# A graph network kernel: counted pieces leave PSUM through ScalarE as bf16, VectorE adds them in SBUF and makes one source one-hot

### Which function is being tuned?

```python
h = relu(layernorm(x)); x = x + gcn3(h, edges)            # three GCN convolutions, with degree norms
h = relu(layernorm(x)); x = x + attention_gru(h, edges, edge_attr_16)
# gcn_conv: agg[dst] += h[src] * dinv[src] * dinv[dst], then the self loop and a bias
# attention_gru: softmax of an edge score by source, weighted sum of targets, then a GRU
```

### What was edited?

ScalarE makes only the second source one-hot (one Abs and one Relu of 128 columns). VectorE makes the first with a comparison, ahead of its two target one-hots. ScalarE copies each counted piece from PSUM to one of two bf16 buffers, in its program between the Abs of pair i and the Relu of pair i - 1; the piece it copies there is that of pair i - 2. VectorE adds the bf16 buffer to the window, three steps behind its one-hots in place of two. TensorE reuses a bank when its copy is made.

```diff
-    R = 4
+    R, EV, EVR, AD = 4, 2, 2, 3
...
-    apart = count_mem("src_apart", [P, R, 2, P], F16)
+    apart = count_mem("src_apart", [P, R, P], F16)
+    piece = count_mem("counted_piece", [P, EVR, HC], BF16)
...
                 if i < NP:
                     if i == 0:
                         act.wait_ge(indexed, 1)
-                    for j in range(2):
-                        last = nc.scalar.activation(apart[:, i % R, j, :], keep["iota"][:, 0:P], ACT.Abs,
-                                                    bias=lo_s[:, j, i:i + 1], scale=-1.0)
-                    last.then_inc(apart_ready, 1)
+                    nc.scalar.activation(apart[:, i % R, :], keep["iota"][:, 0:P], ACT.Abs,
+                                         bias=lo_s[:, 1, i:i + 1], scale=-1.0).then_inc(apart_ready, 1)
+                if EV <= i < NP + EV:
+                    n = i - EV
+                    act.wait_ge(counted, n + 1)
+                    if n >= EVR:
+                        act.wait_ge(added, n - EVR + 1)
+                    nc.scalar.activation(piece[:, n % EVR, :], ps_c[n % R][:], ACT.Copy).then_inc(taken, 1)
                 if 1 <= i <= NP:
                     act.wait_ge(apart_ready, i)
                     if i > R:
                         act.wait_ge(counted, i - R)
-                    nc.scalar.activation(src_hot[:, (i - 1) % R, :, :], apart[:, (i - 1) % R, :, :], ACT.Relu,
+                    nc.scalar.activation(src_hot[:, (i - 1) % R, 1, :], apart[:, (i - 1) % R, :], ACT.Relu,
                                          bias=1.0, scale=-1.0).then_inc(src_hots, 1)
...
                 pe.wait_ge(src_hots, i + 1)
                 pe.wait_ge(dst_hots, i + 1)
                 if i >= R:
-                    pe.wait_ge(added, i - R + 1)
+                    pe.wait_ge(taken, i - R + 1)
...
-            for i in range(NP + 2):
-                if i >= 2 and (i - 2) % (2 * LOADED) == 0:
-                    at = load(win_i, (i - 2) // 2)
+            for i in range(NP + AD):
+                if i >= AD and (i - AD) % (2 * LOADED) == 0:
+                    at = load(win_i, (i - AD) // 2)
                 if i < NP:
                     if i >= R:
                         v.wait_ge(counted, i - R + 1)
+                    nc.vector.tensor_scalar(src_hot[:, i % R, 0, :], keep["iota"][:, 0:P], lo_s[:, 0, i:i + 1], None, ALU.is_equal)
                     for j in range(2):
                         last = nc.vector.tensor_scalar(dst_hot[:, i % R, j, :], keep["iota"][:, 0:HC], idx_s[:, j, i:i + 1], None, ALU.is_equal)
                     last.then_inc(dst_hots, 1)
-                if i >= 2:
-                    v.wait_ge(counted, i - 1)
-                    if i >= 3:
-                        v.wait_ge(added, i - 2)
-                    win = columns[:, :, bass.ds(window_of(i - 2), W)]
-                    nc.vector.tensor_tensor(win, win, ps_c[(i - 2) % R][:].rearrange("p (b c) -> p b c", c=W), ALU.add).then_inc(added, 1)
+                if i >= AD:
+                    n = i - AD
+                    v.wait_ge(taken, n + 1)
+                    if n >= 1:
+                        v.wait_ge(added, n)
+                    win = columns[:, :, bass.ds(window_of(n), W)]
+                    nc.vector.tensor_tensor(win, win, piece[:, n % EVR, :].rearrange("p (b c) -> p b c", c=W), ALU.add).then_inc(added, 1)
```

More of the change, by code:

```diff
@@ L257, in front @@
     dst_hot = count_mem("dst_hot", [P, R, 2, HC], BF16)
-    apart = count_mem("src_apart", [P, R, 2, P], F16)
+    apart = count_mem("src_apart", [P, R, P], F16)
+    piece = count_mem("counted_piece", [P, EVR, HC], BF16)
     WIDE = 2
     far_now, at_w = count_mem("far_now", [P, 2, NP]), count_mem("far_windows", [P, WIDE])
-    indexed, apart_ready, src_hots, dst_hots, counted, added, steps = (
-        sem(n) for n in ("edges_indexed", "src_apart_ready", "src_hots", "dst_hots", "pair_counted", "pair_added", "mid_vsteps"))
+    indexed, apart_ready, src_hots, dst_hots, counted, taken, added, steps = (
+        sem(n) for n in ("edges_indexed", "src_apart_ready", "src_hots", "dst_hots", "pair_counted", "piece_taken", "pair_added", "mid_vsteps"))
     far_hots, far_counted, far_added, far_steps, far_columns = (
@@ L768, in _ @@
                 key_i = spare[:, T:2 * T].bitcast(I32).rearrange("p (j r) -> p j r", j=2)
-                now = [apart[:].rearrange("p r j c -> p (r j c)").bitcast(F32)[:, 0:T].rearrange("p (j r) -> p j r", j=2), far_now[:]]
+                now = [piece[:].rearrange("p r c -> p (r c)").bitcast(F32)[:, 0:T].rearrange("p (j r) -> p j r", j=2), far_now[:]]
                 key = far
```

### What does the profiler show before the change?

One profiled execution on the slowest core, in us unless ns is written; L12 is line 12 of the kernel. 1 busy time (PEld: TensorE's weight loads), 2 busy tenths in 40 slices (PEclk: granted clock), 3 DMA queues, 4 the chain that ended last, 5 costly groups with the idle time before them and its releaser, 6 DMA issues. The chain is left out here.

```text
span 1319.9 us, 33529 instructions
## 1 busy us (share of the span) xinstructions
PE 1016.6 (77%) x9033; PEld 714.1 (54%) x9033; DVE 1107.4 (84%) x5312; ACT 836.7 (63%) x2640; POOL 862.7 (65%) x899
## 2 busy tenths in 40 slices
PE   1247675676678989899798889888887988988873
PEld 0101010011058889888576668666776866766752
DVE  8969997999976767666569988999989799899857
ACT  5648684767630000012379987989879799798743
POOL 1077777577777777576177777777777777777510
PEclk9855555656558989899569985999879599698755
DMA  9001000000010000012355554555555455555201
GB/s 321 1 22 23 18 22 18 18 18 22 17 28 19 23 19 19 17 45 73 111 152 154 149 144 130 154 143 148 145 141 149 132 151 149 137 154 145 68 0 25
DMA packets 98994, 113.01 MB, mean 86 GB/s; under 512 B 27873, under 2 KB 82940, under 8 KB 98812
## 3 DMA queue, kind: packets, MB, share of 16 engines
q0 software_dynamic: 35584, 56.95, 16.3%
q1 hardware_dynamic: 61436, 45.59, 13.0%
q10 hardware_dynamic: 1792, 8.36, 1.5%
HBM read 89.23 MB, written 21.58 MB: 84 GB/s over the span
## 5 line engine op out<-in xcount | busy, mean ns | idle before, releaser
L426 POOL DMA_INDIRECT edge_records<-record_ring,row_i x416 | 407.1, 979 | 209.8 <-issue 124.1
L1071 POOL DMA_INDIRECT row_ring<-target_rows,rec_ring x464 | 447.0, 963 | 143.0 <-issue 125.0
L361 PE MATMUL ps_counts<-dst_hot,src_hot 128*128 128x500 bf16 x416 | 192.1, 575 | 125.2 <-ACT src_hot L491 50.3
L361 PEld LDWEIGHTS ps_counts<-dst_hot,src_hot 128*128 128x128 bf16 x416 | 28.1, 105 | 288.7 <-ACT src_hot L491 214.2
L1166 ACT ACTIVATE by_src<-neg,score 128x128 f32<-128x128 bf16 x464 | 160.0, 393 | 27.2 <-DVE hidden_relu L1235 23.8
L1134 PE MATMUL ps_sum<-row_ring,edge_weight 128*128 128x65 f32 x928 | 170.5, 313 | 0.4
L1158 ACT ACTIVATE turn<-ps_turn 128x512 bf16<-128x512 bf16 x232 | 138.0, 595 | 44.9 <-PE ps_turn L1100 43.2
L1109 PE MATMUL ps_hid<-parts_of_pair,turn 128*128 128x145 bf16 x1392 | 165.1, 249 | 0.2
L745 DVE TENSOR_SCALAR dst_hot<-iota_cols,column_in_window 128x500 bf16<-128x500 f16 x416 | 149.5, 400 | 17.4 <-issue 17.4
L1152 ACT ACTIVATE edge_weight<-by_src,shift 128x128 f32<-128x128 f32 x464 | 157.6, 387 | 0.0
L1218 DVE TENSOR_TENSOR hidden_sum<-ps_hid,row_ring 128x290 f32<-128x290 f32 x232 | 105.3, 454 | 55.0 <-PE ps_hid L1111 36.8
(11 more groups left out here) (255 smaller groups left out, 2178.4 us busy)
## 6 DMA issues: line engine op xcount, KB each, us to landing
parts_of_pair<-source_rows SPq DMA_DIRECT2D x232, 108.8 KB
edge_records<-pad_records ACTq DMA_DIRECT2D x8, 986.0 KB, 12.4
rec_ring<-edge_records SPq DMA_DIRECT2D x58, 136.0 KB
row_ring<-target_rows,rec_ring POOLq DMA_INDIRECT x464
edge_records<-record_ring,row_i POOLq DMA_INDIRECT x416
attr_ring<-in_attr SPq DMA_DIRECT2D x26, 112.0 KB
source_rows<-adjacency SPq DMA_DIRECT2D x25, 108.8 KB
target_rows<-adjacency SPq DMA_DIRECT2D x25, 104.5 KB
```

Of the source, the lines that this page charges most:

```text
L361: last = nc.tensor.matmul(ps_c[s][:], src_hot[:, s, j, :], dst_hot[:, s, j, :], start=(j == 0), stop=(j == 1))
L426: pool.indirect_dma_start(table[:, :], bass.IndirectOffsetOnAxis(ap=row_i[:, t:t + 1], axis=0), ring[:, j % SLOTS, k, :], None).then_inc(s ...
L1071: pool.indirect_dma_start(rows[:, t, :], None, qtable[:, :], bass.IndirectOffsetOnAxis(ap=rec[:, t, 0:1].bitcast(I32), axis=0)).then_inc(g ...
```

### What were the times without the change?

| what | value |
|---|---|
| time, median of 3 (lowest, highest) | 1323.38 us (1322.9, 1323.86) |
| the profiled execution's own time, and its span | 1322.51 us, 1319.9 us |
| busy over the span: TensorE, VectorE, ScalarE, GpSimd | 77%, 84%, 63%, 65% |
| first counting matmul, first matmul of the degrees after it | 73.90 us, 368.8 us |
| busy from 280 to 340 us (60 us): VectorE, ScalarE, TensorE | 58.06, 42.53, 42.06 us |
| granted TensorE clock from 280 to 340 us, as a share of 2.4 GHz | 0.56 |
| VectorE's add of a counted piece, 128x500 | 208 times, 665 ns |
| first and last record write of GpSimd | 66.2 us, 621.0 us |
| GpSimd idle before its first instruction of the attention stage (at 652.24 us) | 30.2 us |

### Did it help?

Run time went up by 8.2%.

The changed kernel took 1431.32 us (median of 4 runs, 1431.01 to 1431.91), the kernel before 1323.14 us beside it. The ratio is 1.0822, with a 95% interval of 1.0804 to 1.0841: 8% slower, 108 us.

The account below looks back on a forecast made before the run. It took a ScalarE-TensorE ring to bound the counting stage: 208 x 2.05 = 426 us plus some 12 us for register loads, against 295 us, 143 us more. Forecast 1464 us, range 1405 to 1490, slower 0.95.

Parts of the forecast that it names:

- ScalarE is tied into a ring of Relu, matmuls, copy: Counting stage: ScalarE's in-order copy precedes the next Relu, so no two pairs overlap between ScalarE and TensorE; 2.05 us a pair.
- The ring is 2.05 us a pair: Counting-stage turn: 1.12 us weight load to ScalarE's release, 0.48 copy to successor, 0.40 Relu result, 0.05 last handover.
- The other two terms, 0.48 and 0.05 us: Within a counting-stage turn: 0.48 us from PSUM copy start to its successor, and 0.05 us estimated for the last handover.
- The clock stays near its low level: TensorE in the counting stage gets sparser, clock already near low at 0.56: 2.05 us a pair nearly throughout, 1.64 if high.
- Some 12 us for register loads: Counting stage: two register loads, which VectorE has less lead to hide, add some 12 us to the 426 us.
- Nothing later gives it back: After the counting stage: convolutions wait for the whole matrix and GpSimd's record writes shift along, so all 143 us remain.
- Before, VectorE alone sets the pace: Counting stage before the change: VectorE takes 1.27 us from add to add, 0.58 the add and 0.69 two target one-hots.
- If the ring does not bind, 1302 us: Counting-stage alternative: VectorE stays the limit with a 0.33 us bf16 add, 1.17 us a pair, 21 us less; faster 0.04.

### Why was the prediction right in the cause and 33 us too high?

The main cause of the slowdown is the order of two instructions in ScalarE's program. The copy of piece n waits for count n and stands ahead of the Relu that count n + 1 needs, so TensorE and ScalarE take turns and no two pairs overlap: 1.89 us a pair where it was 1.27, over 208 pairs. With only these two swapped the kernel fell from 1431.3 to 1319.3 us, the time of the kernel before. The copy and the moved one-hot are no loss in themselves: with the Relu ahead of the copy and half of GpSimd's record writes left out the time was 1268.6 us, against 1306.8 us for the kernel before with the same writes left out. The time of 1431 us lies in the range of 1405 to 1490 us, below the forecast of 1464 us.

- "ScalarE is tied into a ring of Relu, matmuls, copy": right. Besides the swap, leaving out one of the two matmuls of each pair took 0.41 us off each turn and 80 us off the time, though TensorE was idle for nearly half of it.
- "The ring is 2.05 us a pair": too long, and this is the step that missed. It measured 1.89 us. The Relu was taken as 0.40 us from a row of 256 columns, while the changed kernel's has 128 and takes 0.30; with both one-hots back on ScalarE the Relu is 0.41 us again and the ring 2.00 us. From the weight load to ScalarE's release it took 1.06 us, not 1.12; the forecast used the first pair of the run, and why that was longer was not tested. The other two terms, 0.48 and 0.05 us, held. Times 208, the 0.16 us are 33 us, all but 2 of the 35 us by which the forecast rise of 143 us passed the measured 108. (That rise on the 1323 us of before makes 1466 us; the forecast of 1464 us is 2 us less than its own sum.)
- "The clock stays near its low level": right, 0.50 from 100 to 460 us, against 0.56 in the stretch of before. By an estimate it carries much of the loss. A matmul pair took 1.02 us in the ring, where some pairs of the kernel before took 0.58 us. With 0.58 in place of 1.02 a turn would be 1.45 us, and 208 turns and the 12 us of waits about 314 us, in place of the measured 404.8 us (before: 294.9 us). No run held the clock up in the ring, but with one matmul of each pair left out, at a turn of 1.48 us, the stage took 322.3 us. So the order makes the ring, and the low clock, by this estimate, most of its excess length; swapping the two instructions took away both, as the clock of the stage then was 0.69.
- "Some 12 us for register loads": right. ScalarE waited 12.1 us for VectorE there.
- "Nothing later gives it back": right, the stage grew by 109.9 us and the span by 109.3. Record writes come in batches that the stage releases, and GpSimd's idle time before the attention stage stayed at 30 us.
- "Before, VectorE alone sets the pace": this missed, without effect on the sum. The pace of 1.27 us was VectorE's 1.10 us of work plus a stall of 0.16 us while GpSimd wrote records; with half of these writes left out the kernel before took 1306.8 us. That is why the source one-hot, moved to VectorE without the copy, cost about 4 us and not the 33 us that 0.16 us a pair would make: it filled the stall.
- "If the ring does not bind, 1302 us": with the Relu ahead of the copy the kernel took 1319 us. VectorE was faster than the 1.17 us assumed, 1.03 us a pair, but GpSimd's record writes then became the limit: ScalarE and VectorE waited 36.6 and 21.2 us for free record slots, and the convolutions began at 392.8 us (before: 392.1 us). With half of the writes left out as well, the time fell to 1268.6 us. This path had no term for GpSimd, whose waits for records in the stage of before were 17.2 us in all.

### What carries over to other kernels?

When an engine gets a new instruction that waits for another engine, look at what stands behind it in the same program: if that releases the other engine, the two are in a ring, and the pace is the sum of all lengths in it, however idle each engine is. Putting the instruction that releases the other engine ahead of the one that waits for it cost nothing here. Before trusting a gain on the limiting engine, find the next one: here a side task on GpSimd had 17 us to spare in a stage of 295 us, and it took back the gain: with half of its writes left out in both, the kernel with copy, one-hot and better order was 38 us faster than the kernel before, and with all of them no faster.

### What did the runs show of the hardware?

**VectorE and GpSimd can hold each other up.** In the kernel before with half of the record writes, VectorE's two target one-hot comparisons took 0.52 us from the engine while GpSimd was idle and 0.68 us while it wrote. The other way round, GpSimd's writes stretched when VectorE was dense. This is GpSimd's busy time from 100 to 340 us, for the kernel with the Relu ahead of the copy, where GpSimd alone is listed, and then for the kernel before, where it is the last of five engines (columns: stretch, length, busy us and instructions of each engine, clock, DMA share, GB/s):

```profile
100.00:340.00 240.00, 189.71 (x166) 0.72 0.08 19
```

```profile
100.00:340.00 240.00, 159.25 (x346) 23.07 (x344) 221.87 (x551) 165.90 (x547) 172.92 (x179) 0.56 0.08 20
```

That is 189.71 / 166 = 1.14 us a write, against 172.92 / 179 = 0.97. The Trainium skill, page "SBUF — State Buffer", section "SBUF: two separate sides", says that VectorE in a two-port mode and GpSimd share a pair of SBUF ports that is locked for the instruction. That the two engines slow each other agrees with these traces. The extent does not: the 0.16 us stall is far shorter than a whole 0.97 us write, so the lock, if it is the cause, was not held for all that is recorded as the write. Nor is there a stall whenever both work. With one source one-hot moved to VectorE and no copy, VectorE's own work was 1.27 us a pair, as long as the distance of two writes; there the two comparisons took 0.52 us while writes of 0.97 us ran beside them. Whether the cause is this lock no run here isolates.

**The add in bf16 from SBUF takes 0.36 us of the engine, that in float32 from PSUM 0.58 us**, for the same 128x500 elements. The Trainium skill, page "VectorE: DVE Perf Modes", section "Mode 2×_1P — pack two bf16 into one 32-bit read", gives two results per cycle for an add of 16-bit operands, which the shorter time fits, though type and place changed together and no run parts them. The same section asks for 4-byte alignment. The windows here may begin at any column, even or odd; how many begin at an odd one the trace does not show, and no add took over 0.49 us (columns: number of instructions, least, median and longest ns, first and last start):

```profile
L759 DVE TENSOR_TENSOR adjacency<-adjacency,counted_piece x208: 401/474/486, 82.4 to 477.9; 128x500 bf16 x104
```

**The engine's own pace does not show in its busy share.** VectorE was 58 of 60 us busy in the stage before, and where GpSimd wrote, 0.16 of each 1.27 us was a stall inside the recorded length of an instruction.
